# Flamingo block on one core: one gate-bias product for a batch, and eight filling products ahead of the second norm's transposes

## The diff under test

For the two batches whose gate bias is added on TensorE, the bias of all four tiles is written by one product of 128 columns: its moving operand is the same 32 columns read four times. It opens all four accumulations, to which the three split products of each tile are added as before; the order of the bank's writes is otherwise kept. Ahead of the transposes of norm 1, in the second step of the attention, eight products of the zero tile (128x512, float16) are written into bank 2.

```diff
--- before.py
+++ after.py
@@ -528,14 +528,16 @@
                 if n == BATCHES:
                     pe.wait_ge(gw_split, 1)
                 b = n - BATCHES
+                if soon(n):
+                    nc.tensor.matmul(product_bank(n)[:, 0:TE].rearrange("p (t e) -> p t e", t=TPB), bo_pick[:, :],
+                                     bo_rows[:, DIM:DIM + EXPERTS].unsqueeze(1).to_broadcast([2 * KEYS, TPB, EXPERTS]),
+                                     start=True, stop=True)
                 for t in range(TPB):
                     out = cols(product_bank(n), t, EXPERTS)
                     th, tl = cols(xt_hi, b * TPB + t), cols(xt_lo, b * TPB + t)
-                    if soon(n):
-                        nc.tensor.matmul(out, bo_pick[:, :], bo_rows[:, DIM:DIM + EXPERTS], start=True, stop=False)
-                    nc.tensor.matmul(out, th, gw_hi[:, :], start=not soon(n), stop=False)
-                    nc.tensor.matmul(out, th, gw_lo[:, :], start=False, stop=False)
-                    mm = nc.tensor.matmul(out, tl, gw_hi[:, :], start=False, stop=True)
+                    nc.tensor.matmul(out, th, gw_hi[:, :], start=not soon(n), stop=False, skip_group_check=soon(n))
+                    nc.tensor.matmul(out, th, gw_lo[:, :], start=False, stop=False, skip_group_check=soon(n))
+                    mm = nc.tensor.matmul(out, tl, gw_hi[:, :], start=False, stop=True, skip_group_check=soon(n))
                 mm.then_inc(logit_psum, 1)
 
             pe.wait_ge(att_loaded, 16)
@@ -676,6 +678,7 @@
                         cw_transpose(0, pair)
                 scores(Tile(c, r, 1))
                 if (c, r) == (FIRST_C, 1):
+                    keep_warm(8, bank[2])
                     norm_transpose(1)
                 if (c, r) == (FIRST_C, 3):
                     query(1)
```

## The program it belongs to

```python
x = x + tanh(g_xattn) * xattn(layernorm(x), ctx, ctx, mask, side)     # out @ Wo.T + bo at its end
xf = layernorm(x).reshape(-1, 128)
scores = softmax(xf @ gw + gb)                      # gb: the gate bias, 32 experts
weights, indices = top4(scores of the best 4 groups of 8)
y = sum over e of cw[:, e] * (silu(xf @ w1[e] + b1[e]) * (xf @ w3[e] + b3[e])) @ w2[e] + b2[e]
x = x + tanh(g_ffn) * (y + shared(xf))
```

## Where the time went without the edit

| | before |
|---|---|
| time, median of 3 runs (lowest, highest) | 234.95 us (233.33, 235.33) |
| the profiled execution, its own time | 235.44 us |
| its span, first to last instruction | 233.7 us |
| mean granted TensorE clock | 0.988 |
| busy: TensorE products | 216.4 us (93%) |
| busy: VectorE / ScalarE / GpSimd | 180.3 (77%) / 155.0 (66%) / 158.2 us (68%) |
| chain that ended last, shares | TensorE 54%, GpSimd 11%, issue 5%, ScalarE 2% |

### One profiled run, no edit

The page is one execution under the profiler, slowest core; times in us unless marked ns, Lnnn a source line. Parts: engine busy times, 40 slices in busy tenths (PEclk is TensorE's granted clock), DMA queues, the critical chain, the costliest instruction groups (busy, mean ns, idle before and its releaser), DMA issues.

```text
span 233.7 us, 4257 instructions
## 1 busy us (share of the span) xinstructions
PE 216.4 (93%) x1160; PEld 117.4 (50%) x1160; DVE 180.3 (77%) x466; ACT 155.0 (66%) x311; POOL 158.2 (68%) x211
## 2 busy tenths in 40 slices
PE   6759889999999989799999899999999999999983
PEld 2514566867787655344544344444444444444431
DVE  4567988977897756799885989976889876768771
ACT  2348476886786669576779676676666766776661
POOL 1678997998776417888653877666685665555561
PEclk9999999999998899999999999999999999999998
DMA  5896000000000257752055567045467063466301
GB/s 176 288 420 247 4 0 1 1 3 0 0 4 0 68 137 169 179 146 39 11 164 126 126 127 181 1 141 134 126 151 205 31 169 93 105 180 158 112 3 45
DMA packets 12361, 24.94 MB, mean 107 GB/s; under 512 B 1234, under 2 KB 2228, under 8 KB 12340
## 3 DMA queue, kind: packets, MB, share of 16 engines
q1 hardware_dynamic: 12340, 24.69, 38.1%
HBM read 23.38 MB, written 1.31 MB: 106 GB/s over the span
## 4 chain that ended last, share of the span: by engine, by line
PE 54%; POOL 11%; issue 5%; ACT 2%; DVE 1%; POOLq 0%; DVEq 0%
PE bank L486 15%; PE bank L487 15%; PE bank L488 15%; POOL side_lo L1626 7%; PE bank L596 2%; POOL w_lo L1517 2%; PE bank L556 1%; PE bank L609 1%; PE bank L627 1%; PE bank L728 1%; ACT prob_t L864 1%; PE bank L617 0%; PE bank L581 0%; PE bank L580 0%; POOL rstd L1482 0%
## 5 line engine op out<-in xcount | busy, mean ns | idle before, releaser
L1626 POOL TENSOR_TENSOR side_lo<-prob_t,side_hi 128x512 f16<-128x512 f32 x67 | 77.6, 1159 | 42.0 <-ACT side_hi L993 40.4
L1361 DVE SCALAR_TENSOR_TENSOR bank<-bank,fb,score 128x512 f32<-128x512 f32 x63 | 47.6, 755 | 13.7 <-PE bank L488 12.4
L993 ACT ACTIVATE side_hi<-prob_t 128x512 f16<-128x512 f32 x67 | 42.0, 628 | 24.0 <-DVE prob_t L1370 23.8
L985 ACT ACTIVATE score<-bank,fb 128x512 f32<-128x512 f32 x68 | 46.3, 681 | 14.6 <-PE bank L488 13.7
L486 PE MATMUL bank<-xt_hi,w_hi 128*128 128x512 f16 x136 | 51.6, 379 | 0.0
L487 PE MATMUL bank<-xt_lo,w_hi 128*128 128x512 f16 x136 | 51.5, 379 | 0.0
L488 PE MATMUL bank<-xt_hi,w_lo 128*128 128x512 f16 x136 | 51.5, 379 | 0.0
L1370 DVE TENSOR_TENSOR prob_t<-bank,cw_all 128x512 f32<-128x512 f32 x63 | 43.6, 692 | 6.5
L486 PE MATMUL bank<-side_hi,w_hi 128*128 128x512 f16 (+1 forms) x69 | 26.0, 377 | 3.7 <-POOL side_lo L1626 3.5
L488 PE MATMUL bank<-side_hi,w_lo 128*128 128x512 f16 (+1 forms) x69 | 25.9, 376 | 0.0
L487 PE MATMUL bank<-side_lo,w_hi 128*128 128x512 f16 (+1 forms) x69 | 25.9, 376 | 0.0
(11 more groups left out here) (165 smaller groups left out, 365.8 us busy)
## 6 DMA issues: line engine op xcount, KB each, us to landing
cw_all<-cw_scratch SPq DMA_DIRECT2D x24, 512.0 KB, 6.2
cw_all<-cw_scratch SPq DMA_DIRECT2D x8, 384.0 KB, 5.1
w_raw<-w_in SPq DMA_DIRECT2D x3, 960.0 KB, 10.0
x<-x_in SPq DMA_DIRECT2D x4, 256.0 KB, 8.2
cw_all<-cw_scratch SPq DMA_DIRECT2D x8, 128.0 KB, 2.8
fside<-fside_in SPq DMA_DIRECT2D x1, 768.0 KB, 9.3
y_out<-x SPq DMA_DIRECT2D x3, 256.0 KB, 6.5
att<-att_in SPq DMA_DIRECT2D x1, 512.0 KB, 5.0
```

The lines of the kernel that those rows point to most:

```text
L985: nc.scalar.activation(silu[:, par, :], bank[2 * par][:, :], ACT.Silu, bias=cols(fb, FB_B1 + j, 1)).then_inc(silu_ready, 1)
L993: nc.scalar.activation(h_hi[:, (b + r) % HBUFS, :], h_v[:, (b + r) % 2, :], ACT.Copy).then_inc(h_hi_ready, 1)
L1361: nc.vector.scalar_tensor_tensor(h_u[:, :], h_u[:, :], cols(fb, FB_B3 + j, 1), silu[:, par, :], ALU.add, ALU.mult).then_inc(u_ready, 1)
L1626: nc.gpsimd.tensor_tensor(h_lo[:, at, :], h_v[:, (b + r) % 2, :], h_hi[:, at, :], ALU.subtract)\
```

## On the chip

New time over old: 0.9938, so faster.

| | before | after |
|---|---|---|
| time, median (lowest, highest), 22 runs each | 235.2 us (233.33, 237.15) | 232.79 us (232.31, 234.71) |
| ratio of the times | | 0.9938, 95% interval 0.9912 to 0.9965 |
| the profiled execution: its time, its span, mean granted clock | 235.44, 233.7 us, 0.988 | 232.31, 230.5 us, 0.998 |

The ratio means 1.5 us less, with an interval of 0.8 to 2.1 us. It and the medians (2.4 us apart) differ because the executions of either kernel lie in clusters, some 1 to 2 us apart, and a median jumps from one cluster to the next. The fastest executions are a steadier mark: 233.33 against 232.31 us, 1.0 us.

What follows compares the result with a forecast made beforehand. It took TensorE as busy for 93% of the span, with ScalarE and GpSimd leading after 84 us. Direct gain 0.4 us, partly absorbed, and four chances in ten of regaining 1.7 us of clock; forecast 234.4 us, range 232.5 to 235.8.

Steps and rivals of the forecast that it cites:

- the direct gain: At both gate-bias batches (56 and 71 us): fewer loads and products were to save 0.4 us in all.
- the case that the half clock goes: Behind the second logits: a denser stretch may remove the 3.7 us dip, bringing about 233 us; four chances in ten.
- fillers: Eight filling products before the second norm's transposes: about 1.7 us in a 1.97 us wait, costing and giving back nothing.
- the size of the gain of one batch: Each gate-bias batch: dropping three loads and products of some 0.11 us, adding 0.04 us, gives about 0.3 us.
- the first batch hides partly behind VectorE: At 56 us: part of that batch's 0.3 us gain was to hide behind VectorE's softmax work.
- the second counts in full: At 71 us: TensorE is on the chain of waits there, so 0.3 us should count.
- Absorption by ScalarE and GpSimd: After 84 us, where these two lead the chain: they were to absorb part of the gain, in the likeliest case.
- The half clock behind the second logits: Clock granted at 0.54 for 3.7 us with TensorE busy; 1.7 us lost; its removal got four chances in ten.

## Afterwards

### Why the prediction was right or wrong

The prediction was 234.4 us in a range of 232.5 to 235.8 us, with a change within 1% as the likeliest case. The median came to 232.79 us, near the low end of the range, and the ratio to 0.9938 (0.9912 to 0.9965). The direction was right; the direct gain was more than twice what it said (1.0 us, not 0.4). That the median lies inside the range is in part luck: it stands 1.6 us under the predicted 234.4 us, the direct gain was mispriced, and by the prediction's own sum a time near 233 us belongs to the case that the half clock goes, to which it gave four chances in ten. The fall of the medians by 2.4 us is also more than the ratio's 1.5 us, as a median jumps between clusters of executions.

**The main cause** of the outcome is the gate bias, and in it the switch between products of 64 rows and of 128 rows. Before, each batch of logits went into and out of a 64-row product four times, and each time the next product started only after 0.11 us, where other small products start 0.02 to 0.04 us apart. The stretch of the second batch, from its first bias product to the weighted values behind it, took 1.07 us before and 0.46 us after. Three runs show the cause: with the one bias product and no fillers the ratio is 0.9938, that of the whole change; with four bias products a batch as before, but all ahead of the split products, the stretch takes 0.50 us, so their number is not the cause; with four bias products in their old places but with 128 rows of weights, half of them zero, it takes 0.41 us, so neither their place nor the change of weights is, and the kernel's fastest execution takes 232.19 us. The Trainium skill, "TensorEngine Tiling (Array Packing)", section "Tiling Modes", states that a change of the tiling mode, and not merely of the tile, drains the engine, and lists tiles of 64 rows as a mode of their own. These traces agree that such a change costs, and give the size: a distance of 0.11 us, some 0.09 us above the 0.025 us of the kernel with 128 rows. That this time is a drain they do not show. The Trainium skill, "TensorE: Matmul & The Clock Gate", section "Part 1: The HAM clock gate", names about 25 ns as the least distance of two small products; the split products follow after 0.02 to 0.04 us here.

**The step that failed: the size of the gain of one batch.** The prediction put the cost on each dropped bias product ("some 0.11 us each", 0.3 us a batch), and so left the four tiles' split products at their old pace. It counted three products; what goes away are three products and six switches. Inside the stretch before stood seven of them (four out of the 64-row product, three back into it): 7 x 0.11 + 9 other distances of some 0.03 us is 1.04 us. After, one is left: 0.15 us from the longer bias product to the next, and 12 distances of 0.026 us, is 0.46 us. Measured were 1.07 and 0.46 us. The distances in the trace of before (0.11, 0.04, 0.02, 0.11 us) had shown it: only those into and out of the 64-row product were long.

**What reaches the end.** The prediction held that the first batch hides partly behind VectorE, and that the second counts in full. It is the other way round. With one bias product in the first batch only, the score products around those logits came 0.61 us closer together (4.53 to 3.92 us) and the fastest execution fell by 0.59 us; with it in the second only, they came 0.41 us closer than with four bias products at full clock (5.19 to 4.78 us) and the fastest execution fell by 0.40 us. There the transposes of the router's weights now wait 0.2 us for ScalarE's `expd`, for which nothing waited in the profile before. Together 1.0 us, and not 0.4 us.

**Absorption by ScalarE and GpSimd.** It was expected after 84 us and did not come. From the last tile's first score product to the first feed-forward product are 14.88 us both after the change and, with four bias products a batch and full clock there, in the kernel with the fillers alone; from there to the end were 141.80 us before and 141.72 us after.

**The fillers** were to fill a wait and cost nothing, and this was read rightly. They end 0.24 us before `xn` (0.2 us was forecast), and alone they give a ratio of 1.0009 (0.9975 to 1.0043). What the prediction could not see in one profile is that without them the clock does fall there in some executions: with the one bias product in the second batch only and no fillers, it was granted at 0.58 from 18 to 22 us, behind 1.94 us of idle TensorE. The loss of 0.66 us is gone at 31 us, where TensorE waits for ScalarE.

**The half clock behind the second logits.** The prediction gave its going four chances in ten, for 1.7 us. In the profiled pair it is gone; the profile with the fillers alone, which has the same four bias products and full clock there, puts its cost at 0.74 us up to the next score product (5.93 us before, against 5.19) and 0.89 us from there to the first feed-forward product (15.77 against 14.88 us), 1.6 us in all. But over many executions its share in the gain can't be told from none: the direct gain of 1.0 us makes a ratio of 0.9957, which lies in the intervals of the whole change and of the bias product alone. The difference of the two estimates, 0.4 to 0.5 us, may be fewer half-clock stretches; and with the long second batch kept, 3 of 12 executions ran at full clock throughout. What decides whether the clock falls at 74 us stays open.

### What to carry to other kernels

Read a run of small TensorE products by the distances of their starts and by their forms: where 64 rows stand next to 128 rows, the distance at each border is 0.11 us here in place of 0.02 to 0.04 us. Putting all 64-row products together leaves two borders, and padding them to 128 rows with zeros leaves none, which gave the shortest stretch of the variants tried (0.41 us).

The same form is still in the kernel after. In each of the 16 tiles the output bias is a product of 64 rows between products of 128:

```profile
71.81 0.31 PE L567 MATMUL bank<-att,o_n 128*128 128x128 f32 x1
72.05 0.23 PE L610 MATMUL bank<-bo_rows,bo_pick 64*128 64x128 f16 x1
72.20 0.49 PE L611 MATMUL bank<-x,att 128*128 128x128 f32 x2
```

The way in takes 0.24 us here, where the same transpose is followed by a 128-row product after 0.11 us (88.61 to 88.72 us in the kernel before). No run changed this product, so what it would bring at the end is not known.

A dropped product is worth what the distances around it shrink by, not its share of the count. Fillers can keep the clock, but keeping it is worth something only where TensorE is what the next stage waits for, so look for the next wait behind them first.

### What was not expected of the hardware

- Between float16 products of 32 columns, one of 64 rows is reached after 0.11 us and left after 0.11 us. With 128 rows the same sixteen products, each with its own load of 128x128 weights, follow one another after 0.02 to 0.03 us.
- The mean clock of one kernel differs from one execution to the next, and the profiles show half-clock stretches in three places. None in 58 executions of the kernel before had a mean clock of 0.995 or more, against 14 of 22 after the change. The stretches cost from nothing (18 to 22 us) through 1.5 us (31 us) to 1.6 us (74 us), by what waits behind them. The mean clock alone does not tell the time: 232.36 us at 0.992 and 234.43 us at 0.991 are executions of one kernel.
